# Another layout in DRAM for the score operands of two attention layers, and another order in the first one's opening

## The chip, the cores and the metric

The program runs on one core of a Trainium2 chip. Its engines are TensorE (PE, with its weight loads as PEld), VectorE (DVE), ScalarE (ACT), GpSimd (POOL) and SyncE (SP, which here only issues DMAs); each runs its own list of instructions in order, and they wait for one another on semaphores. The core has 16 DMA engines. The metric is the device time of one execution in microseconds; lower is better.

## The reference, cut to what matters

Eight batches of 256 tokens of width 256 pass through two pairs of layers, each a cross-attention with 16 heads of 16 dimensions and a mixture of experts.

```
x: (8, 256, 256)   ctx: (8, 256, 256)   mask: one row of 256 keys for each batch

x = x + attention0(layernorm(x), ctx, mask)   # q = xn Wq' + bq, k = ctx Wk' + bk, v = ctx Wv' + bv
                                              # score = q k', -1e9 where the mask is set; softmax over keys
                                              # (softmax v) Wo' + bo
x = x + mixture0(layernorm(x))                # 4 experts, the best one for each token, gelu
x = x + attention1(layernorm(x), ctx)         # no biases, score / 4; a list of pairs of 64 x 64 blocks, softmax within
                                              # each pair, results of a query block added up; Wo'
x = x + mixture1(layernorm(x))                # 8 experts, the best two for each token, relu, layer norm at the end
```

## The kernel before, in words

The program is written out by hand, engine by engine: each engine's block issues its instructions in the order of the code, and nothing reorders them later. It has four phases: a dense attention (to about 300 us), a mixture, a sparse attention (from 514.9 us to about 770) and a mixture. The change is in the two attentions.

An attention works batch by batch in steps 0 to 7. In step i TensorE makes the transposed scores of batch i (L1059), ACT their exponentials (L719), POOL multiplies by the counts of the mask (L477) and TensorE forms the outputs (L1086). In the same step the scores of batch i+1 are made once more in the other orientation (L1036, in the dense layer with an added row of floors, L1039), so that DVE can take each query's maximum (L801), and batch i+2 is projected, split and stored. An opening does the last two jobs for batches 0 and 1 ahead of step 0.

Scores are computed in bf16 from numbers split in three: q and k become a high, a middle and a low part (`a_parts`; ACT makes `high` and `middle`, DVE in the dense layer and POOL in the sparse one `rest` and `low`). A head's 16 dimensions have to stand in six slots of 16 partitions, 96 in all, so that one matmul of 96 rows adds the six products that matter. This turn goes through DRAM: SP writes the three parts (`parts<-a_parts`: `store_part` L404 in the opening, `store_parts` L365 in a step), waits for the transfer, and reads them back as a stack into `a_qs` and `a_ks` (`stack_first` L411, `stack` L376). A stack is cut in a low half (heads 0 to 7) and a high half (8 to 15); only the k stack of batch 0 is read whole. The slots of q hold the parts 0, 0, 1, 0, 2, 1 and those of k 0, 1, 0, 2, 0, 1.

```
sp.dma_start(dst[slot * DK:(slot + 1) * DK, heads, :],
             c.parts_dram[n, part].rearrange("(h d) q -> d h q", d=DK)[:, heads, :]).then_inc(done, 16)
```

Behind the 96 partitions of `a_qs` lie the max rows: the negative maxima, turned by TensorE (L1047), split by DVE (L808, L810) and moved there by SP (`max_rows`, L387). TensorE's L1059 needs them. All these transfers are in SP's queue, q1.

The dense opening also prepares small items: the transposed output weights, the floors of the masked keys (`turn_floor`, `sum_floor`, `allowed`, `unseen`), and the kept rows (`spread_keep` on TensorE, `kept_in` L652 on ACT). SP sends `unseen` to DRAM (L442, L448) and the three-way split output bias `bo` (made by DVE in L928 to L936) to the row where TensorE uses it (L446). DVE also takes the layer norm statistics of the tokens in four groups (`take`, `deviations`, L854 to L859 and L94 to L100; ACT's `root`, L619, between them). Group 2 has four tiles of 128 tokens and group 3 eight.

Of the kernel before, what the change touches and what calls it, by code (L numbers as in the profile page):

```python
# [22 lines left out]
ALU = mybir.AluOpType  # L23
# [12 lines left out]
Q_PART = (0, 0, 1, 0, 2, 1)  # L36
K_PART = (0, 1, 0, 2, 0, 1)
# [33 lines left out]
class Core:  # L71
    pass

# [165 lines left out]
def attention(nc, c, ins, layer):  # L239
# [9 lines left out]
    with ExitStack() as st:  # L249
# [49 lines left out]
        def stacked(b):  # L299

            return 2 * SLOTS * 16 * b - SLOTS * 16
# [45 lines left out]
        def _(sp):  # L347
# [10 lines left out]
            def store_parts(b):  # L358
                left, ready = counts(stacked(b), b + 1)
                if later(b):  # L360
                    sp.wait_ge(s["stack_lo"], left)
                    sp.wait_ge(s["stack_hi"], left)
                for n, (split, stored) in enumerate((("q_parts", "q_sent"), ("k_parts", "k_sent"))):
                    sp.wait_ge(s[split], ready)
                    sp.dma_start(c.parts_dram[n].rearrange("a (t p) q -> p a t q", p=P), parts[n][:, :, :, :]).then_inc(s[stored], 16)  # L365

            def stack(b, p, half):

                read, sent = counts(H * (b - 2) + (half + 1) * H // 2, 16 * (b + 1))
# [3 lines left out]
                for n, (dst, order, stored) in enumerate(((qs[p], Q_PART, "q_sent"), (ks[p], K_PART, "k_sent"))):  # L373
                    sp.wait_ge(s[stored], sent)
                    for slot, part in enumerate(order):
                        sp.dma_start(dst[slot * DK:(slot + 1) * DK, heads, :],  # L376
                                     c.parts_dram[n, part].rearrange("(h d) q -> d h q", d=DK)[:, heads, :]).then_inc(done, 16)
# [24 lines left out]
            def store_part(b, n):  # L402
                sp.wait_ge(s[("q_parts", "k_parts")[n]], b + 1)
                sp.dma_start(c.parts_dram[n].rearrange("a (t p) q -> p a t q", p=P), parts[n][:, :, :, :]  # L404
                             ).then_inc(s[("q_sent", "k_sent")[n]], 16)

            def stack_first(n, heads, done):
                dst, order, stored = ((qs[0], Q_PART, "q_sent"), (ks[0], K_PART, "k_sent"))[n]
                sp.wait_ge(s[stored], 16)
                for slot, part in enumerate(order):  # L410
                    sp.dma_start(dst[slot * DK:(slot + 1) * DK, heads, :],  # L411
                                 c.parts_dram[n, part].rearrange("(h d) q -> d h q", d=DK)[:, heads, :]).then_inc(s[done], 16)
# [14 lines left out]
            stack_first(1, slice(0, H), "k_first")  # L427
            if sparse:
                fetch(2)
            store_part(0, 0)  # L430
# [6 lines left out]
            sp.wait_ge(s["k_first"], SLOTS * 16)  # L437
            store_parts(1)
            stack(1, 1, 0)
            if not sparse:  # L440
                sp.wait_ge(s["item"], 4)
                sp.dma_start(c.unseen_dram[0:2].rearrange("(o b) k -> o (b k)", o=1), c.unseen[:, 0:2 * S]).then_inc(s["unseen_out"], 16)  # L442
            max_rows(0, 0)
            if not sparse:
                sp.wait_ge(s["bo_step"], 5)
                sp.dma_start(c.bo3[:, :], bo_part).then_inc(s["bo_out"], 16)  # L446
                sp.wait_ge(s["item"], 16)
# [93 lines left out]
        def _(act):  # L541
# [29 lines left out]
            def high(b, n, src, ready, sent, done):  # L571
                act.wait_ge(ready, b + 1)
                if later(b):
                    act.wait_ge(sent, 16 * b)
                nc.scalar.copy(parts[n][:, 0], src[:, :, :]).then_inc(done, 1)
# [88 lines left out]
            if not sparse:  # L664
                c_first(0)
                x_first(0)
                floor_rows(0, 2 * QT)
                k_high(0)
                middle(0, 1, kf, s["k_rest"], s["k_mid"])
                high(0, 0, qf, s["qf"], s["q_sent"], s["q_hi"])  # L670
                c_first(1)
                x_first(1)
                middle(0, 0, qf, s["q_rest"], s["q_mid"])
                woT_in(0)
                allow(1, 0)
                allow(2, 1)
                unseen_in(3, 0)
                high(1, 0, qf, s["qf"], s["q_sent"], s["q_hi"])
                middle(1, 0, qf, s["q_rest"], s["q_mid"])
                k_high(1)  # L680
                middle(1, 1, kf, s["k_rest"], s["k_mid"])
                root(2)
# [4 lines left out]
                act.wait_ge(s["keep"], 2)  # L687
                for g in range(1, 4):
                    kept_in(3 + g, g)
                floor_rows(2 * QT, NT)  # L690
                for b in range(2, B):
                    allow(5 + b, b)
                for g in range(1, 4):
                    unseen_in(12 + g, g)
                root(3)
# [18 lines left out]
            for i, p, has_max, has_prep in steps(act):  # L714
                for n in range(H):
# [40 lines left out]
        def _(dve):  # L756
# [103 lines left out]

            def deviations(n):
# [32 lines left out]
            else:  # L894
# [12 lines left out]
                q_low(0)  # L907
                q_out(1)
# [5 lines left out]
                k_low(1)  # L914
                dve.wait_ge(F["x_rest"], 16)
                take(2)
                deviations(2)
            if sparse:
                dve.wait_ge(s["mzero"], 1)
            for n in range(H):  # L920
                maximum(0, n)
            max_parts(0)
            take(3)
            deviations(3)
            if not sparse:
                dve.wait_ge(F["bo"], 16)
                bo, left = c.bo_row, c.bo_rest
                nc.vector.tensor_copy(bo_part[:, 0, :], bo).then_inc(s["bo_step"], 1)  # L928
                dve.wait_ge(s["bo_step"], 1)
                nc.vector.tensor_tensor(left, bo, bo_part[:, 0, :], ALU.subtract).then_inc(s["bo_step"], 1)  # L930
                dve.wait_ge(s["bo_step"], 2)
                nc.vector.tensor_copy(bo_part[:, 1, :], left).then_inc(s["bo_step"], 1)
                dve.wait_ge(s["bo_step"], 3)
                nc.vector.tensor_tensor(left, left, bo_part[:, 1, :], ALU.subtract).then_inc(s["bo_step"], 1)
                dve.wait_ge(s["bo_step"], 4)
                nc.vector.tensor_copy(bo_part[:, 2, :], left).then_inc(s["bo_step"], 1)  # L936
            for i, p, has_max, has_prep in steps(dve):
# [4 lines left out]
                for n in range(H):  # L942
# [5 lines left out]
                    if sparse:  # L948
                        if n >= 8:
                            invert(i, n // 4 - 2, n % 4)  # L950
                        elif later(i):
                            invert(i - 1, n // 4 + 2, n % 4)
                    elif n == LAST_OUTPUTS + 1 and later(i):
# [26 lines left out]
        def _(pe):  # L980
# [174 lines left out]
            if sparse:  # L1155
# [9 lines left out]
                pe.wait_ge(s["k_first"], SLOTS * 16)  # L1165
            else:
# [13 lines left out]
                sum_floor(3, 0)  # L1180
                pe.wait_ge(s["v"], 2)
                keys(1, 1)
                pe.wait_ge(s["k_first"], SLOTS * 16)
# [9 lines left out]
            if not sparse:  # L1193
                turn_floor(11, 6)
                turn_floor(12, 7)
                for g in range(1, 4):
                    sum_floor(12 + g, g)
# [796 lines left out]
```

## Time and profile before

| | us |
|---|---|
| median of 3 runs | 1026.71 (1021.74, 1026.71, 1027.05) |
| profiled execution, its own time | 1022.73 |
| its span | 1021.0 |
| PE busy | 831.7 (81%) |
| DVE busy | 645.3 (63%) |
| ACT busy | 457.2 (45%) |
| POOL busy | 424.6 (42%) |
| mean granted TensorE clock | 0.896 of full speed |
| dense opening, first scores to step 0 | 41.65 to 76.63 |
| sparse attention, start to first scores of step 0 in L1059 | 514.9 to 557.64 |

The span is cut off at its ends by what the profiler sees, so the execution's own time is 1.7 us longer. PE is at work in most of the span; the two stretches in the last rows are those in which it waits for parts, stacks, max rows or items.

### The profile page before, as it was taken

What the parts mean: (1) busy time and instruction counts of PE and PEld (TensorE: products, weight loads), DVE (VectorE), ACT (ScalarE), POOL (GpSimd) and SP (SyncE); (2) the same over time, 40 slices, a digit from 0 to 9 for tenths busy, and PEclk for the clock granted to TensorE, in tenths of its full rate; (3) what the DMA queues carried; (4) which work ended last, traced back from release to release, by engine and by line L of the source; (5) the groups of instructions that cost most, each with busy time, mean ns of one, the idle gap of its engine ahead of it and who ended that gap; (6) DMA issues with size and microseconds to landing.
All of it is one profiled execution on the core that took longest, in us unless ns stands there. A gap on an engine that the chain in (4) does not pass through costs nothing. (4 is left out here: it accounts for less than half of the span.)

```text
span 1021.0 us, 19967 instructions
## 1 busy us (share of the span) xinstructions
PE 831.7 (81%) x6406; PEld 628.1 (62%) x6407; DVE 645.3 (63%) x1350; ACT 457.2 (45%) x763; POOL 424.6 (42%) x412
## 2 busy tenths in 40 slices
PE   5448999999984869999955899999885639999954
PEld 4326656566542859999832566666553639999941
DVE  5456688887733632222258799999976756656657
ACT  4254434444341344444241666666562225555522
POOL 2104676656783022222121355556453015555522
PEclk9678999999997579999975999999997559999987
DMA  6604445445412201111066555554311202222235
GB/s 170 136 23 124 106 105 143 110 126 116 120 43 69 97 27 42 32 41 32 22 119 170 134 137 131 139 142 137 100 45 53 83 22 68 70 70 72 70 113 169
DMA packets 127715, 95.10 MB, mean 93 GB/s; under 512 B 15994, under 2 KB 120607, under 8 KB 127520
## 3 DMA queue, kind: packets, MB, share of 16 engines
q1 hardware_dynamic: 104976, 58.75, 23.3%
q10 hardware_dynamic: 17104, 20.25, 6.0%
q0 software_dynamic: 5568, 15.25, 5.0%
q8 instruction: 37, 0.61, 0.3%
q14 instruction: 30, 0.25, 0.1%
HBM read 66.88 MB, written 26.50 MB: 91 GB/s over the span
## 5 line engine op out<-in xcount | busy, mean ns | idle before, releaser
L719 ACT ACTIVATE a_pt<-ps 128x512 f32<-128x512 f32 x256 | 144.9, 598 | 162.5 <-PE ps L1059 146.0
L477 POOL TENSOR_TENSOR a_pt<-a_pt,a_counts 128x512 int32<-128x512 int32 x128 | 163.8, 1303 | 120.7 <-ACT a_pt L719 120.0
L801 DVE TENSOR_REDUCE a_m<-ps 128x2 f32<-128x512 f32 (+1 forms) x256 | 164.6, 680 | 53.7 <-PE ps L1039 35.7
L1036 PE MATMUL ps<-a_ks,a_qs 96*128 96x256 bf16 x512 | 115.1, 294 | 46.2 <-DVE a_m L801 21.8
L1839 PE MATMUL ps<-f_xsT,f_w 128*128 128x128 f32 x1232 | 150.8, 279 | 0.0
L1839 PEld LDWEIGHTS ps<-f_xsT,f_w 128*128 128x128 f32 x1232 | 146.2, 196 | 0.1
L1869 PE MATMUL ps<-w,f_hT 128*128 x616 | 142.8, 380 | 2.1 <-DVE f_y L1676 1.3
L1869 PEld LDWEIGHTS ps<-w,f_hT 128*128 128x128 f32 x616 | 112.6, 190 | 15.8 <-issue 2.9
L1649 DVE TENSOR_TENSOR f_hT<-ps,f_b 128x512 f32<-128x512 f32 (+1 forms) x58 | 50.2, 866 | 111.0 <-PE ps L1839 109.9
L830 DVE RECIPROCAL a_sums<-a_sums 128x128 f32<-128x128 f32 x128 | 112.8, 919 | 6.4 <-ACT a_out L606 6.4
L1059 PE MATMUL ps<-a_qs,a_ks 99*128 99x256 bf16 (+1 forms) x512 | 94.9, 277 | 18.3 <-ACT a_pt L719 11.0
L1036 PEld LDWEIGHTS ps<-a_ks,a_qs 96*128 96x128 bf16 x512 | 47.1, 101 | 94.5 <-DVE a_m L801 49.6
L1423 POOL DMA_INDIRECT f_xs<-normed,f_source x58 | 59.3, 1023 | 106.9 <-DVE f_source L1642 83.9
L1487 ACT COPY f_w<-w 128x1024 f32 (+1 forms) x58 | 76.6, 1325 | 26.7 <-issue 16.6
L1498 ACT ACTIVATE f_hT<-f_hT 128x512 f32<-128x512 f32 (+1 forms) x58 | 44.7, 770 | 88.8 <-DVE f_hT L1649 88.8
L1059 PEld LDWEIGHTS ps<-a_qs,a_ks 99*128 99x128 bf16 (+1 forms) x512 | 44.5, 99 | 52.6 <-ACT a_pt L719 22.8
L1086 PE MATMUL ps<-a_pt,a_vz 128*32 128x256 f32 x1024 | 70.9, 396 | 5.3 <-POOL a_pt L477 4.0
L1086 PE MATMUL ps<-a_pt,den_ones 128*32 128x256 f32 x1024 | 69.5, 390 | 0.0
L1039 PE MATMUL ps<-floor,identb 128*128 128x256 bf16 (+1 forms) x256 | 67.2, 291 | 0.0
L1438 POOL DMA_INDIRECT results<-f_y,f_target x39 | 40.1, 1027 | 57.4 <-DVE f_y L1676 57.4
L1438 POOL DMA_INDIRECT results<-y_carried,f_target x19 | 18.7, 986 | 104.3 <-DVE y_carried L1678 104.3
L485 POOL TENSOR_TENSOR a_sums<-a_sums,a_times 128x256 f32<-128x256 f32 x32 | 23.2, 726 | 91.9 <-DVE a_sums L830 91.7
(286 smaller groups left out, 1264.4 us busy)
## 6 DMA issues: line engine op xcount, KB each, us to landing
w<-in_L_ffn_W ACTq DMA_DIRECT2D x32, 512.0 KB, 4.1
parts<-a_parts SPq DMA_DIRECT2D x32, 384.0 KB, 3.0
a_qs<-parts SPq DMA_DIRECT2D x192, 64.0 KB, 2.8
a_ks<-parts SPq DMA_DIRECT2D x168, 64.0 KB, 2.9
normed<-f_xn SPq DMA_DIRECT2D x8, 512.0 KB, 3.3
w<-results SPq DMA_DIRECT2D x10, 256.0 KB, 6.5
ctx<-in_ctx SPq DMA_DIRECT2D x8, 256.0 KB, 3.3
ctx_carried<-in_ctx SPq DMA_DIRECT2D x8, 256.0 KB, 4.2
```

The costliest lines, as they stand in the source:

```text
L477: nc.gpsimd.tensor_tensor(bits, bits, counts[p][:, :], ALU.mult).then_inc(s["p"], 1)
L719: nc.scalar.activation(pt[:, n % PB, :], ps_st[:, n % 2, :], ACT.Exp).then_inc(s["p" if sparse else "exp"], 1)
L801: nc.vector.tensor_reduce(dst, src, AX.X, ALU.max).then_inc(s["max"], 1)
L830: nc.vector.reciprocal(quarter, quarter).then_inc(s["rec"], 1)
L1036: op = nc.tensor.matmul(ps_s[:, n % 2, t * S:(t + 1) * S], qs[p][0:SROWS, head(n), t * P:(t + 1) * P], ks[p][0:SROWS, head(n), :], start=T ...
L1039: op = nc.tensor.matmul(ps_s[:, n % 2, t * S:(t + 1) * S], c.identb[:, :], c.floor[:, bass.ds(QT * b + t, 1), :].rearrange("p o k -> p (o ...
L1059: op = nc.tensor.matmul(ps_st[:, n % 2, t * S:(t + 1) * S], ks[p][0:KROWS, head(n), t * P:(t + 1) * P], qs[p][0:KROWS, head(n), :], start= ...
L1086: op = nc.tensor.matmul(out, lhs, rhs, start=start, stop=stop, tile_position=(0, 32 * g), skip_group_check=not sparse)
L1423: nc.gpsimd.indirect_dma_start(out=xs[q][:, :], out_offset=None, in_=xn_dram[:, :], in_offset=bass.IndirectOffsetOnAxis(ap=source[:, j:j + ...
L1487: nc.scalar.copy(w1[p][:, :], c.w1[:, bass.ds(e * (KT * F), KT * F)]).then_inc(s["w1"], 1)
L1839: op = nc.tensor.matmul(ps_h[p][:, f * P:(f + 1) * P], w1[p][:, k * F + f * P:k * F + (f + 1) * P], xsT[p][:, k, :], start=k == 0, stop=k ...
L1869: op = nc.tensor.matmul(ps_y, hT[p][:, f, :], c.w2[:, bass.ds(e * (FT * D) + f * D, D)], start=f == 0, stop=f == FT - 1)
```

## The change

The DRAM tensor of parts changes its order from [which, part, 256 rows, query] to [which, part, dimension, head, query]. So one dimension of eight heads is a contiguous row of 4 KB instead of eight rows of 512 B. A store becomes three DMAs, one for each part, and a stack becomes three instead of six: slots 0 to 2, 3 and 4, and 5. For q these are parts 0, 1 and 2, read with a copy dimension of size 3, 2 and none; for k they are the parts 0 to 2, 0 and 1, and 0. The waits count 48 where they counted 16 or 96. This holds for both layers, and so does one change of order: the high half of batch 1's stacks is now issued in the opening, ahead of the first max rows, and no longer in step 0.

The rest is the dense opening's order alone. SP issues both stores before the k stack, and `unseen` behind that; `bo` goes before the max rows. On PE `spread_keep` moves ahead of the scores of batch 0, and the floor items stand one beside each of heads 7 to 15. On ACT the kept rows come between the parts of batch 1, and `root(2)` last. On DVE the bias split comes early, the statistics of group 2 behind the maxima, those of group 3 into step 0, with `root(3)` in head 12 of that step on ACT.

```diff
-Q_PART = (0, 0, 1, 0, 2, 1)
-K_PART = (0, 1, 0, 2, 0, 1)
+RUNS = ((0, 0, 3), (3, 1, 2), (5, 2, 1))
...
+def store_rows(eng, c, n, parts):
+    for a in range(3):
+        yield eng.dma_start(c.parts_dram[n, a].rearrange("d (t h) q -> h d t q", t=KT), parts[:, a])
+
+def stack_rows(eng, c, n, dst, heads):
+    for first, part, count in RUNS:
+        rows = dst[first * DK:(first + count) * DK, heads, :]
+        if n:
+            yield eng.dma_start(rows, c.parts_dram[1, 0:count, :, heads, :].rearrange("s d h q -> (s d) h q"))
+        else:
+            one = c.parts_dram[0, part, :, heads, :].unsqueeze(0)
+            yield eng.dma_start(rows, one.broadcast_to([count] + list(one.shape)[1:]))
...
             store_part(0, 1)
-            stack_first(1, slice(0, H), "k_first")
             if sparse:
+                stack_first(1, slice(0, H), "k_first")
                 fetch(2)
-            store_part(0, 0)
+                store_part(0, 0)
+            else:
+                store_part(0, 0)
+                stack_first(1, slice(0, H), "k_first")
+                sp.wait_ge(s["item"], 4)
+                sp.dma_start(c.unseen_dram[0:2].rearrange("(o b) k -> o (b k)", o=1), c.unseen[:, 0:2 * S]).then_inc(s["unseen_out"], 16)
...
             stack(1, 1, 0)
-            if not sparse:
-                sp.wait_ge(s["item"], 4)
-                sp.dma_start(c.unseen_dram[0:2].rearrange("(o b) k -> o (b k)", o=1), c.unseen[:, 0:2 * S]).then_inc(s["unseen_out"], 16)
-            max_rows(0, 0)
+            stack(1, 1, 1)
             if not sparse:
                 sp.wait_ge(s["bo_step"], 5)
                 sp.dma_start(c.bo3[:, :], bo_part).then_inc(s["bo_out"], 16)
+            max_rows(0, 0)
...
-                if has_max:
+                if has_max and later(i):
                     stack(i + 1, 1 - p, 1)
...
+                    if n == 12 and not sparse and not later(i):
+                        root(3)
...
             for n in range(H):
                 scores_q(0, 0, n)
-                if not sparse and n in (4, 5, 6):
-                    spread_keep(n, n - 3)
-                if not sparse and n in (9, 11, 13, 15):
-                    turn_floor((n + 5) // 2, (n - 5) // 2)
+                if not sparse and n >= 7:
+                    g, third = divmod(n - 4, 3)
+                    sum_floor(n, g) if third == 2 else turn_floor(n, 2 * g + third)
...
-    c.parts_dram = nc.dram_tensor("parts", [2, 3, D, S], BF16, kind="Internal").ap()
+    c.parts_dram = nc.dram_tensor("parts", [2, 3, DK, H, S], BF16, kind="Internal").ap()
```

SP's list in the dense opening, before, from the first store to the first batch of step 0 (`a_marks` are rows that pick a batch's mask, `w` holds `unseen` and the split bias, `a_mp` the max rows):

```order
L404 DMA parts<-a_parts 128x6x256
L411 DMA a_ks<-parts 16x16x256 x6
L404 DMA parts<-a_parts 128x6x256
L411 DMA a_qs<-parts 16x8x256 x12
...
L365 DMA parts<-a_parts 128x6x256 x2
L376 DMA a_qs<-parts 16x8x256 x6
L376 DMA a_ks<-parts 16x8x256 x6
L442 DMA unseen_keys<-w 1x512
L387 DMA a_qs<-a_mp 1x16x256 x2
L446 DMA bo<-w 3x1x256
```

And the same place now:

```order
L78 DMA parts<-a_parts 8x32x256 x6
L87 DMA a_ks<-parts 48x4096
L87 DMA a_ks<-parts 32x4096
L87 DMA a_ks<-parts 16x4096
L452 DMA unseen_keys<-w 1x512
L90 DMA a_qs<-parts 48x1x2048
L90 DMA a_qs<-parts 32x1x2048
L90 DMA a_qs<-parts 16x2048
...
L87 DMA a_ks<-parts 16x2048
L465 DMA bo<-w 3x1x256
L405 DMA a_qs<-a_mp 1x16x256 x2
```

The shapes are those of the side written. Both stores of batch 0 now stand together, `unseen` stands ahead of the q stacks, and the three DMAs of each half stack are there twice for q and twice for k of batch 1 ahead of `bo` and the max rows.

DVE's list in the dense opening, before, around the maxima of batch 0 (`a_m<-ps`):

```order
L343 TENSOR_TENSOR a_parts<-a_kf,a_parts 128x512
L854 BN_STATS stat<-x 128x6 x4
L857 BN_AGGR mv<-stat 128x2 x4
...
L801 TENSOR_REDUCE a_m<-ps 128x2 x16
L808 TENSOR_SCALAR a_mp<-ps 16x256
L810 SCALAR_TENSOR_TENSOR a_mp<-ps,a_mp 16x256
L854 BN_STATS stat<-x 128x6 x8
...
L928 CAST w<-w 1x256
```

And now:

```order
L355 TENSOR_TENSOR a_kf<-a_kf,a_parts 128x512
L824 TENSOR_REDUCE a_m<-ps 128x2 x2
L361 TENSOR_TENSOR a_parts<-a_kf,a_parts 128x512
L824 TENSOR_REDUCE a_m<-ps 128x2 x14
L831 TENSOR_SCALAR a_mp<-ps 16x256
L833 SCALAR_TENSOR_TENSOR a_mp<-ps,a_mp 16x256
L877 BN_STATS stat<-x 128x6 x4
L880 BN_AGGR mv<-stat 128x2 x4
```

The four statistics that stood ahead of the maxima now stand behind them, the eight have left the opening for step 0, and the bias split has left this place for one ahead of it.

## Rows read from the trace of the kernel before

**Rows 1.** TensorE's waits, 24 to 82 us: total us, times, longest

```profile
PE ps L1036 <- DMA a_qs<-parts: 9.2, 1, 9.2
PE ps L1152 <- ACT kept L652: 6.6, 1, 6.6
PE ps L1036 <- issue: 6.4, 1, 6.4
PE ps L1036 <- DVE a_m L801: 2.5, 1, 2.5
```

**Rows 2.** Timeline of the dense opening: start us, us, engine, line, operation, [idle before]

```profile
24.57 0.38 SPq L404 DMA_DIRECT2D parts<-a_parts  x1
26.13 0.69 DVE L343 TENSOR_TENSOR a_parts<-a_qf,a_parts 128x512 bf16<-128x512 f32 x1 [0.87 <-ACT a_parts L579]
27.34 2.79 SPq L411 DMA_DIRECT2D a_ks<-parts  x6
41.65 0.37 PE L1036 MATMUL ps<-a_ks,a_qs 96*128 96x256 bf16 x1 [9.15 <-DMA a_qs<-parts]
45.24 1.29 DVE L801 TENSOR_REDUCE a_m<-ps 128x2 f32<-128x512 f32 x2
53.86 0.29 SPq L442 DMA_DIRECT2D unseen_keys<-w  x1
68.10 2.69 DVE L854 BATCH_NORM_STATS2 stat<-x 128x6 f32<-128x256 f32 x8
71.94 1.28 ACT L719 ACT_TABLE_LOAD   x1
74.70 0.84 SPq L446 DMA_DIRECT2D bo<-w  x1
76.63 0.37 PE L1036 MATMUL ps<-a_ks,a_qs 96*128 96x256 bf16 x1 [6.35 <-issue]
```

**Rows 3.** DMA queues of the page: packets, MB, share of 16 engines

```profile
q1 hardware_dynamic: 104976, 58.75, 23.3%
q10 hardware_dynamic: 17104, 20.25, 6.0%
```

**Rows 4.** Windows: us, busy time of PE, PEld, DVE, ACT, POOL, PEclk, DMA share, GB/s

```profile
25.50:26.50 1.00, 0.41 (x6) 0.22 (x4) 0.37 (x1) 1.00 (x4) 0.00 (x0) 1.00 1.06 284
92.00:92.40 0.40, 0.40 (x5) 0.37 (x3) 0.00 (x0) 0.40 (x2) 0.00 (x0) 1.00 1.03 387
90.50:91.75 1.25, 1.25 (x12) 1.00 (x11) 0.00 (x0) 0.78 (x2) 0.94 (x1) 1.00 0.98 298
518.00:520.00 2.00, 0.40 (x1) 0.43 (x2) 1.49 (x3) 1.96 (x4) 0.49 (x2) 0.50 0.40 40
```

**Rows 5.** Timeline of a dense step and the next one's start

```profile
109.97 0.28 PE L1036 MATMUL ps<-a_ks,a_qs 96*128 96x256 bf16 x1
131.73 0.38 SPq L365 DMA_DIRECT2D parts<-a_parts  x1
141.00 0.28 PE L1036 MATMUL ps<-a_ks,a_qs 96*128 96x256 bf16 x1
```

**Rows 6.** Timeline of the sparse opening

```profile
519.19 0.38 SPq L404 DMA_DIRECT2D parts<-a_parts  x1
523.66 2.79 SPq L411 DMA_DIRECT2D a_ks<-parts  x6
529.76 0.38 SPq L404 DMA_DIRECT2D parts<-a_parts  x1
557.64 0.61 PE L1059 MATMUL ps<-a_qs,a_ks 104*128 104x256 bf16 x2 [2.79 <-DMA a_qs<-a_mp]
```

**Rows 7.** Timeline of two sparse steps

```profile
585.47 0.39 PE L1059 MATMUL ps<-a_qs,a_ks 104*128 104x256 bf16 x2 [1.64 <-DMA a_qs<-a_mp]
598.96 1.52 SPq L365 DMA_DIRECT2D parts<-a_parts  x2
612.47 0.39 PE L1059 MATMUL ps<-a_qs,a_ks 104*128 104x256 bf16 x2
```

More of the change, by code:

```diff
@@ L364, in store_parts @@
                     sp.wait_ge(s[split], ready)
-                    sp.dma_start(c.parts_dram[n].rearrange("a (t p) q -> p a t q", p=P), parts[n][:, :, :, :]).then_inc(s[stored], 16)
+                    for dma in store_rows(sp, c, n, parts[n]):
+                        dma.then_inc(s[stored], 16)
             def stack(b, p, half):
-                read, sent = counts(H * (b - 2) + (half + 1) * H // 2, 16 * (b + 1))
+                read, sent = counts(H * (b - 2) + (half + 1) * H // 2, 48 * (b + 1))
                 heads, done = slice(half * H // 2, (half + 1) * H // 2), s["stack_hi" if half else "stack_lo"]
@@ L372, in stack @@
                     sp.wait_ge(s["st_ps"], read)
-                for n, (dst, order, stored) in enumerate(((qs[p], Q_PART, "q_sent"), (ks[p], K_PART, "k_sent"))):
+                for n, (dst, stored) in enumerate(((qs[p], "q_sent"), (ks[p], "k_sent"))):
                     sp.wait_ge(s[stored], sent)
-                    for slot, part in enumerate(order):
-                        sp.dma_start(dst[slot * DK:(slot + 1) * DK, heads, :],
-                                     c.parts_dram[n, part].rearrange("(h d) q -> d h q", d=DK)[:, heads, :]).then_inc(done, 16)
+                    for dma in stack_rows(sp, c, n, dst, heads):
+                        dma.then_inc(done, 16)
             def max_rows(b, p):
@@ L403, in store_part @@
                 sp.wait_ge(s[("q_parts", "k_parts")[n]], b + 1)
-                sp.dma_start(c.parts_dram[n].rearrange("a (t p) q -> p a t q", p=P), parts[n][:, :, :, :]
-                             ).then_inc(s[("q_sent", "k_sent")[n]], 16)
+                for dma in store_rows(sp, c, n, parts[n]):
+                    dma.then_inc(s[("q_sent", "k_sent")[n]], 16)
             def stack_first(n, heads, done):
[L408 to L412, printed above, removed]
+                dst, stored = ((qs[0], "q_sent"), (ks[0], "k_sent"))[n]
+                sp.wait_ge(s[stored], 48)
+                for dma in stack_rows(sp, c, n, dst, heads):
+                    dma.then_inc(s[done], 16)
             def mark_rows():
@@ L446, in _ @@
                 sp.dma_start(c.bo3[:, :], bo_part).then_inc(s["bo_out"], 16)
+            max_rows(0, 0)
+            if not sparse:
                 sp.wait_ge(s["item"], 16)
@@ L677, in _ @@
                 unseen_in(3, 0)
+                act.wait_ge(s["keep"], 2)
                 high(1, 0, qf, s["qf"], s["q_sent"], s["q_hi"])
+                kept_in(4, 1)
                 middle(1, 0, qf, s["q_rest"], s["q_mid"])
+                kept_in(5, 2)
                 k_high(1)
+                kept_in(6, 3)
                 middle(1, 1, kf, s["k_rest"], s["k_mid"])
-                root(2)
+                floor_rows(2 * QT, NT)
                 count_in(0, 0)
@@ L686, in _ @@
                 fall_in(1, 1)
-                act.wait_ge(s["keep"], 2)
                 for g in range(1, 4):
[L689 to L695, printed above, removed]
+                    allow(4 + 3 * g, 2 * g)
+                    allow(5 + 3 * g, 2 * g + 1)
+                    unseen_in(6 + 3 * g, g)
+                root(2)
             if sparse:
@@ L859, in take, with split_bias @@
                 nc.vector.tensor_scalar(c.mv[:, lo:hi, 1], c.mv[:, lo:hi, 1], LN_EPS, None, ALU.add).then_inc(s["eps"], 1)
+            def split_bias():
+                dve.wait_ge(F["bo"], 16)
+                bo, left = c.bo_row, c.bo_rest
+                nc.vector.tensor_copy(bo_part[:, 0, :], bo).then_inc(s["bo_step"], 1)
+                dve.wait_ge(s["bo_step"], 1)
+                nc.vector.tensor_tensor(left, bo, bo_part[:, 0, :], ALU.subtract).then_inc(s["bo_step"], 1)
+                dve.wait_ge(s["bo_step"], 2)
+                nc.vector.tensor_copy(bo_part[:, 1, :], left).then_inc(s["bo_step"], 1)
+                dve.wait_ge(s["bo_step"], 3)
+                nc.vector.tensor_tensor(left, left, bo_part[:, 1, :], ALU.subtract).then_inc(s["bo_step"], 1)
+                dve.wait_ge(s["bo_step"], 4)
+                nc.vector.tensor_copy(bo_part[:, 2, :], left).then_inc(s["bo_step"], 1)
             def deviations(n):
@@ L907, in _ @@
                 q_low(0)
+                split_bias()
                 q_out(1)
@@ L913, in _ @@
                 k_rest(1)
[L914 to L917, printed above, removed]
             if sparse:
@@ L921, in _ @@
                 maximum(0, n)
+                if n == 1 and not sparse:
+                    k_low(1)
             max_parts(0)
[L923 to L936, printed above, removed]
+            if sparse:
+                take(3)
+                deviations(3)
+            else:
+                dve.wait_ge(F["x_rest"], 16)
+                take(2)
+                deviations(2)
             for i, p, has_max, has_prep in steps(dve):
@@ L952, in _ @@
                             invert(i - 1, n // 4 + 2, n % 4)
+                    elif n == 10 and not later(i):
+                        take(3)
+                    elif n == 13 and not later(i):
+                        deviations(3)
                     elif n == LAST_OUTPUTS + 1 and later(i):
@@ L1164, in _ @@
                 pe.wait_ge(s["kf"], 2)
-                pe.wait_ge(s["k_first"], SLOTS * 16)
+                pe.wait_ge(s["k_first"], len(RUNS) * 16)
             else:
@@ L1180, in _ @@
                 sum_floor(3, 0)
+                spread_keep(4, 1)
+                spread_keep(5, 2)
                 pe.wait_ge(s["v"], 2)
                 keys(1, 1)
-                pe.wait_ge(s["k_first"], SLOTS * 16)
+                spread_keep(6, 3)
+                pe.wait_ge(s["k_first"], len(RUNS) * 16)
             for n in range(H):
                 scores_q(0, 0, n)
-                if not sparse and n in (4, 5, 6):
-                    spread_keep(n, n - 3)
-                if not sparse and n in (9, 11, 13, 15):
-                    turn_floor((n + 5) // 2, (n - 5) // 2)
+                if not sparse and n >= 7:
+                    g, third = divmod(n - 4, 3)
+                    sum_floor(n, g) if third == 2 else turn_floor(n, 2 * g + third)
             if not sparse:
@@ L1193, in _ @@
             if not sparse:
[L1194 to L1197, printed above, removed]
                 pe.wait_ge(s["item"], 16)
```

6 lines of the change are left out of this document (3 added, 3 removed).

## Prediction, made before the changed kernel ran

> **What bounds the kernel now.** I read the page first. TensorE (PE) is busy 81% of the span, and the change takes nothing off it; what it can move is TensorE's waiting, and only where the two attention layers run. So the second view was TensorE's waits in the dense opening, 24 to 82 us: four of them make up 24.7 us [rows 1]. The third was the timeline there [rows 2], which says what each wait hangs on. SP issues the k store at 24.57 and the six k stacks at 27.34; these hold SP for 2.79 us, so the q store goes out only behind them, the q stacks behind that, and the first scores start at 41.65 after 9.15 us of idle. Then DVE's first maximum comes at 45.24, since four statistics of the next tokens stand ahead of it (2.5 us of TensorE). The 6.6 us wait goes through ACT to a store of `unseen` that SP issues at 53.86, although its data is old. The 6.35 us wait that ends at 76.63 hangs on `bo`, which DVE splits behind 2.69 us of statistics and which SP sends at 74.70. Had these been the whole story, the new order would gain over 20 us. The fourth view, the windows and queues [rows 3, 4], says what the new transfers cost, and there lies the case.
>
> **How wide a DMA is.** Each row moved is a packet, and each DMA adds one closing packet per DMA engine that it uses. Counted from the program, the 53 DMAs of q10 move 16,256 rows, all with an outer dimension that 16 divides: 16,256 + 53 x 16 = 17,104, exactly what the profile has [rows 3]. The 513 DMAs of q1 move 97,062 rows; with 16 engines each that were 105,270 packets, 294 more than the profile has. If a DMA uses the largest number up to 16 that divides the outer dimension of both sides, then the dense marks (two DMAs of 2 rows) lack 28, the sparse marks (two of 8) 16, the maxima of the sparse layer (16 of 4 rows) 192, three single-row transfers 45, and `bo` (3 rows) 13: 294. Narrow ones also share the low engines: while the two 8-row mark DMAs ran, the DMA share was 0.40 at 40 GB/s [rows 4], and the k store behind them landed 4.47 us after its issue (519.19 to 523.66 [rows 6]), against 2.77 us in the dense opening (24.57 to 27.34 [rows 2]).
>
> By that count the change makes transfers narrower. The store was one DMA of 128 partitions (16 engines, 48 rows of 512 B each); now it is three whose DRAM side begins with 8, so 8 engines move 96 rows each. The k stack was six DMAs of 16; now 48, 32 and 16 rows of 4 KB, all 16 wide. The q stack reads a part once and writes it three times, twice and once, with the copies outermost: 3, 2 and 16 engines. No row shows a DMA with repeated copies, so its width is the bet here. The Trainium skill ("DMA: Bandwidth & Descriptors", Rules for kernel authors) says that a leading broadcast of c copies confines a DMA to at most c engines; by it the q stack is that narrow, which no run here shows yet.
>
> Prices: 512 B rows moved at 284 GB/s over 16 engines [rows 4], 29 ns per row and engine; the mean of q1 is 36 (23.3% of 16 x 1021 us by 104,976 packets). I take 31. Rows of 4 KB ran at 387 GB/s in a good stretch (169 ns) and at 298 in a longer one (220 ns); I take 175, nearer the first because few engines would pull at once. A store's 2.77 us less 48 x 0.029 leaves 1.4 us, split into 1.0 ahead of the first row and 0.5 behind the last. So on engines 0 and 1 a store takes 96 x 0.031 = 3.0 us (before 1.4), half a q stack 33 x 0.175 = 5.8, half a k stack 6 x 0.175 = 1.05.
>
> **The change part by part.** *A, dense opening.* The k store's rows run from 25.6 to 28.6 and it lands at 29.0; the q parts are written at 26.13 + 0.69, so the q store follows on the same engines and lands at 32.0. The k stack (six rows of 8 KB, 2.1 us) is in front of the low q stack, which then ends at 33.6 + 5.8 + 0.5 = 39.9: 1.75 before 41.65. The statistics are out of DVE's way, `unseen` leaves at about 34 and the kept items need no wait, so the maxima of batch 0 end near 56 (16 of some 0.65 us, as in the row of 45.24, from about 41 with TensorE's items between, an estimate), and TensorE's own stalls there go; the split of `bo` lies in DVE's wait for the q store. But the next thing is late: the high q stack holds the low engines to 45.2, then come the marks (two DMAs, 32 rows of 512 B on engine 0, 1.0, and 0.6 of gaps), both stores of batch 1 (6.0) and, now ahead of the max rows and `bo`, both halves of its stacks (2 x 6.85). That is 45.2 + 1.6 + 6.0 + 13.7 + 0.5 = 67.0. `bo` (3 rows) and the max rows lie behind on the same engines, and step 0 waits for both. It starts at 67.0 instead of 76.63: -9.6. At 169/29 ns it is 65.4, at 220/36 ns 76.0, so -11 to -1.
>
> *B, statistics put into step 0.* Eight statistics of 2.69 us and their rest (about 1 us) now stand between maxima of step 0, and root(3) inside a run of exponentials brings two more table loads of 1.28 us [rows 2]. DVE and ACT have gaps there; +2 (0 to +5).
>
> *C, dense steps.* In a step that starts at 109.97 the k store is issued at 131.73 and the next step starts at 141.00 [rows 5]; its first eight heads need the low stack. New: 1.0 + 3.0 + 5.8 + 1.05 + 0.5 = 11.3 us from 131.73, 143.0. Of these 2.0 us I charge 1.3, because DVE, which comes to that step's first maximum later than TensorE to its scores, takes up some. Five such boundaries: +6.5 (0 by the low prices and that slack, +14 by the high).
>
> *D, sparse opening.* Here the order stays, except that the high half of batch 1's stacks moves ahead of the max rows. The q store is issued at 529.76 and lands at 534.2; the low stack 1.0 + 5.8 + 0.5 later at 541.5, the high at 547.3. Then, from 546.8, engine 0 carries its share of 1 MB of the rows that the first mixture returned (fetch(3), 2.7 us at 387 GB/s), two stores (6.0), two halves of both stacks (13.7) and the max rows' own turn (1.5, the 0.5 in it): about 571, where the trace has 557.64 [rows 6]. +13 (+11 to +21).
>
> *E, sparse steps.* The stores go out at 598.96 and the max rows are used at 612.47 [rows 7], 13.5 us later; one step earlier the same rows were waited for 1.64 us. New: 1.0 + 6.0 + 6.85 + 0.5 + 1.2 for the max rows = 15.6. That is 2.1 late. Steps without a wait have some of it to spare, and a step after a wait catches up some; I charge a good third, 0.75, in each of six, +4.5 (0 to +15).
>
> SP's issues fall from 26 to 18 per batch; what SP saves lies ahead of transfers that are late now, so I count 0. Sum: -9.6 + 2 + 6.5 + 13 + 4.5 = +16.4 on the profiled execution's own 1022.73 us (0.4% under the median, 1026.71): **1039 us**.
>
> **The rivals.** *All 16 engines carry the broadcast DMAs.* Then the low q stack lands at 33, everything for step 0 by 55, and TensorE and DVE alone set its start, near 53.5: A is -23, C and E nothing, D -1, B +2: 1001. For it speaks that no row shows a copy dimension; against it the exact 294. *The narrow DMAs are hidden.* Low prices (A -11), D at +11 with 2 caught up, the steps covered by their slack: C 0, E 0, B 0: about 1021, no change. Against it speak the 2.79 and 1.64 us waits for max rows in the sparse layer, which show no spare room. *The low engines saturate in the steps.* Engines 0 and 1 carry per batch 2 x 3.0 + 2 x 6.85 = 19.7 us of a 27 us step; from about 200 ns per 4 KB row the max rows of each sparse step are some 4 us late and nothing is caught up: A -6, B +3, C +10, D +17, E +15 = +39: 1062, slower than before at its worst point. For it speaks the slow stretch of 298 GB/s.
>
> **How the numbers follow.** Forecast with its own range 1028 to 1052: 0.57. All engines: 0.15. Hidden: 0.15. Saturated: 0.13. Half a per cent, 5 us, is about what a measurement tells here. The first rival is faster; of the hidden case 0.06 is faster, 0.08 the same; the forecast's low end gives 0.04 to the same. So faster 0.21, same 0.12, slower 0.67. The range takes in the first rival but its low end and the last to its middle: 1001 to 1062.
>
> **What would show it.** Right: q1 with 53,862 rows and 4,330 closing packets, 58,192 in all; a DMA share under 0.3 while q stacks land; first dense scores near 40, step 0 near 67, with TensorE waiting for `bo` or the max rows; the sparse layer's first L1059 matmul (there under a new line number) near 571. Wrong: 5,194 closing packets or more, q stacks landed in 2 us, step 0 before 56. A is wrong if TensorE still waits for the kept items; C if dense steps keep the 31.0 us from 109.97 to 141.00; E if sparse steps stay below 28.

## The result, and the profile after

The changed kernel takes 1104.67 us (median of 4 runs, 1102.03 to 1105.61) against 1026.53 for the kernel before in the same comparison: 1.0768 times as long, 95% interval 1.073 to 1.0806. The forecast was slower, 1039 us with a range to 1062; slower it is, by 78 us instead of 12. The profiled execution has a span of 1103.8 us, 82.8 more than before, at a mean granted clock of 0.863 instead of 0.896.

The queue q1 on the new page (packets, MB, share of 16 engines) answers to [rows 3]:

```profile
q1 hardware_dynamic: 58192, 58.73, 20.3%
```

58,192 packets are the number that the prediction named, to the last one: the transfers are as narrow as it said. TensorE's longest waits in attention over the whole span (total us, times, longest), for [rows 1]:

```profile
PE ps L1069 <- DMA a_ks<-parts: 54.9, 11, 6.2
PE ps L1069 <- DMA a_qs<-parts: 19.4, 2, 12.9
...
PE ps L1069 <- DMA bo<-w: 14.8, 1, 14.8
...
PE ps L1069 <- issue: 10.4, 1, 10.4
...
PE ps L1092 <- DMA a_qs<-a_mp: 5.8, 1, 5.8
```

The first wait is the new thing. It stands at the start of eleven steps of the two layers, and its name is that of the k stack, which lands last. (L1069 is the old L1036, L1092 the old L1059, L1119 the old L1086.)

TensorE's timeline at the places of the forecast (start us, us, engine, line, operation, [idle before]):

```profile
41.47 0.37 PE L1069 MATMUL ps<-a_ks,a_qs 96*128 96x256 bf16 x1 [6.45 <-DMA a_qs<-parts]
...
70.62 0.37 PE L1069 MATMUL ps<-a_ks,a_qs 96*128 96x256 bf16 x1 [14.82 <-DMA bo<-w]
...
103.10 0.61 PE L1092 MATMUL ps<-a_qs,a_ks 99*128 99x256 bf16 x2 [3.04 <-ACT a_pt L740]
...
107.22 0.40 PE L1069 MATMUL ps<-a_ks,a_qs 96*128 96x256 bf16 x1
...
143.47 0.39 PE L1069 MATMUL ps<-a_ks,a_qs 96*128 96x256 bf16 x1 [5.24 <-DMA a_ks<-parts]
...
182.06 0.39 PE L1069 MATMUL ps<-a_ks,a_qs 96*128 96x256 bf16 x1 [5.82 <-DMA a_ks<-parts]
...
295.07 0.39 PE L1069 MATMUL ps<-a_ks,a_qs 96*128 96x256 bf16 x1 [5.45 <-DMA a_ks<-parts]
...
547.70 2.45 PE L1056 MATMUL ps<-wT,cT_carried 128*128 128x256 f32 x8 [2.92 <-PEq L1945]
...
608.58 0.61 PE L1092 MATMUL ps<-a_qs,a_ks 104*128 104x256 bf16 x2 [5.80 <-DMA a_qs<-a_mp]
...
639.81 1.03 PE L1069 MATMUL ps<-a_ks,a_qs 96*128 96x256 bf16 x4 [6.20 <-DMA a_ks<-parts]
...
847.37 0.60 PE L1092 MATMUL ps<-a_qs,a_ks 104*128 104x256 bf16 x4
```

The same places in the kernel before that no group shows yet, the start of the step five behind the one of 109.97, the start of the sparse opening and the last transposed scores:

```profile
265.69 0.28 PE L1036 MATMUL ps<-a_ks,a_qs 96*128 96x256 bf16 x1
...
514.94 2.92 PE L1023 MATMUL ps<-wT,cT_carried 128*128 128x256 f32 x8 [2.93 <-PEq L1914]
...
766.30 0.60 PE L1059 MATMUL ps<-a_qs,a_ks 104*128 104x256 bf16 x4
```

The differences between these rows and those of [rows 2, 5, 6] split the 82.8 us:

| stage (term) | before, us | after, us | change | forecast |
|---|---|---|---|---|
| to step 0 of the dense layer (A) | 76.63 | 70.62 | -6.0 | -9.6 |
| step 0, to the first scores of step 1 (B) | 33.34 | 36.60 | +3.3 | +2 |
| five dense steps (C) | 155.72 | 187.85 | +32.1 | +6.5 |
| from there to the sparse opening | 249.25 | 252.63 | +3.4 | 0 |
| sparse opening (D) | 42.70 | 60.88 | +18.2 | +13 |
| sparse steps (E) | 208.66 | 238.79 | +30.1 | +4.5 |
| the rest | 254.70 | 256.43 | +1.7 | 0 |

So the two terms for the steps, C and E, hold 62 us of the 83. (Some expectations below take step 0 of the changed kernel to end at 109.77, the seventh score matmul of step 1, and so speak of 5.8 us lost in it; to the first one, at 107.22, it is 3.3.) The windows show what a dense step looks like (columns as in [rows 4]). The first row is of the kernel before:

```profile
141.00:172.26 31.26, 28.80 (x268) 18.98 (x269) 25.35 (x39) 13.70 (x25) 20.73 (x17) 1.00 0.51 121
```

The others are of the changed one:

```profile
143.47:182.06 38.59, 31.37 (x269) 20.75 (x269) 25.57 (x37) 13.90 (x25) 20.65 (x16) 0.90 0.37 97
143.47:150.00 6.53, 6.53 (x32) 4.80 (x33) 2.77 (x4) 1.76 (x3) 1.27 (x1) 0.52 0.13 50
...
182.06:188.60 6.54, 6.54 (x37) 4.93 (x38) 3.26 (x5) 1.77 (x3) 1.27 (x1) 0.60 0.13 50
...
135.00:136.00 1.00, 0.45 (x4) 0.14 (x4) 1.00 (x1) 1.00 (x3) 1.00 (x2) 1.00 0.93 143
```

The step is 7.3 us longer. 5.8 of that is the wait at its end, and TensorE is busy 2.6 us more with the same matmuls (31.37 against 28.80): behind the wait at 143.47 the granted clock is 0.52 for 6.5 us, the lower of the two levels of 1.2 and 2.4 GHz for nearly all of that time (behind the waits that end at 182.06, 220.12, 257.55 and 295.07 it is 0.60 to 0.64 over about as long). Less idle time elsewhere takes about 1 back. In those 6.5 us the DMA share is 0.13, that of two engines of 16, and 50 GB/s flow: the high q stack, alone. At 135 to 136, while the low k stack moves too, 15 of 16 engines are busy but only 143 GB/s flow.

### The profile page after: what moved, and what is told of

Same layout as the page of the kernel before. It is cut to its first block and busy times, and to the rows that moved or that the text cites. A ratio compares the mean times of both kernels' runs of the same rounds, so it can differ in the third digit from the quotient of the medians.

```text
span 1103.8 us, 19845 instructions
## 1 busy us (share of the span) xinstructions
PE 851.7 (77%) x6405; PEld 642.8 (58%) x6407; DVE 650.3 (59%) x1350; ACT 461.2 (42%) x765; POOL 424.7 (38%) x412
## 3 DMA queue, kind: packets, MB, share of 16 engines
q1 hardware_dynamic: 58192, 58.73, 20.3%
## 5 line engine op out<-in xcount | busy, mean ns | idle before, releaser
L1069 PE MATMUL ps<-a_ks,a_qs 96*128 96x256 bf16 x512 | 126.0, 316 | 113.8 <-DMA a_ks<-parts 54.9
L1069 PEld LDWEIGHTS ps<-a_ks,a_qs 96*128 96x128 bf16 x512 | 50.5, 108 | 167.0 <-issue 97.1
L1092 PE MATMUL ps<-a_qs,a_ks 99*128 99x256 bf16 (+1 forms) x512 | 98.9, 286 | 20.4 <-ACT a_pt L740 13.6
L1092 PEld LDWEIGHTS ps<-a_qs,a_ks 99*128 99x128 bf16 (+1 forms) x512 | 45.9, 101 | 55.9 <-ACT a_pt L740 25.1
L1119 PE MATMUL ps<-a_pt,a_vz 128*32 128x256 f32 x1024 | 71.7, 399 | 4.9 <-POOL a_pt L498 3.6
L1072 PE MATMUL ps<-floor,identb 128*128 128x256 bf16 (+1 forms) x256 | 73.6, 311 | 0.0
L1119 PE MATMUL ps<-a_pt,den_ones 128*32 128x256 f32 x1024 | 70.3, 394 | 0.0
```

Of the source, the lines that this page charges most:

```text
L1069: op = nc.tensor.matmul(ps_s[:, n % 2, t * S:(t + 1) * S], qs[p][0:SROWS, head(n), t * P:(t + 1) * P], ks[p][0:SROWS, head(n), :], start=T ...
L1072: op = nc.tensor.matmul(ps_s[:, n % 2, t * S:(t + 1) * S], c.identb[:, :], c.floor[:, bass.ds(QT * b + t, 1), :].rearrange("p o k -> p (o ...
L1092: op = nc.tensor.matmul(ps_st[:, n % 2, t * S:(t + 1) * S], ks[p][0:KROWS, head(n), t * P:(t + 1) * P], qs[p][0:KROWS, head(n), :], start= ...
L1119: op = nc.tensor.matmul(out, lhs, rhs, start=start, stop=stop, tile_position=(0, 32 * g), skip_group_check=not sparse)
```

## The experiments

The theory after the result: the q stacks run on three and two engines; each stack lands late, TensorE idles, its clock falls, and the next stores go out later still. Rivals: rows of 4 KB are slow however many engines carry them; or the new order is to blame.

| kernel | median us | ratio to before, 95% interval | sparse opening starts | sparse opening | sparse steps |
|---|---|---|---|---|---|
| before, after | 1026.53, 1104.67 | 1.0768 (1.073 to 1.0806) | 514.9, 547.7 | 42.7, 60.9 | 208.7, 238.8 |
| e1 six wide DMAs for q | 1011.91 | 0.9863 (0.9836 to 0.989) | 502.0 | 47.4 | 209.9 |
| e2 order alone | 1016.26 | 0.9915 (0.9881 to 0.9949) | 500.6 | 49.2 | 209.5 |
| e3 layout alone | 1113.87 | 1.0862 (1.0819 to 1.0905) | 565.1 | 55.3 | 236.6 |
| e4 e1, statistics back in the opening | 1014.47 | 0.9891 (0.9862 to 0.992) | 499.9 | 46.9 | 211.0 |
| e5 k stacks cut | 1064.12 | 1.0386 (1.034 to 1.0432) | 529.5 | 61.2 | 217.6 |
| e6 high half behind max rows | 1099.05 | 1.0714 (1.0674 to 1.0754) | 546.3 | 54.7 | 245.4 |
| e7 e1 and e6 | 1015.1 | 0.9895 (0.9859 to 0.9931) | 502.5 | 42.8 | 216.3 |
| e8 e7, `bo` and statistics early | 1011.51 | 0.986 (0.9824 to 0.9896) | 497.0 | 43.0 | 215.9 |
| e9 e8, sparse high half in step 0 | 1008.85 | 0.9856 (0.9826 to 0.9885) | 496.2 | 43.0 | 213.3 |
| e10 e8, sparse high half ahead | 1011.26 | 0.9899 (0.9865 to 0.9934) | 496.5 | 46.2 | 206.4 |

The last three columns are from one profiled execution each: the first sparse matmul (which sums up the dense layer and the first mixture), from there to the first L1092, from there to the last. These executions took 3 to 5 us more than the median in e1, e6 and e7 (1014.86, 1103.87, 1019.23) and 4.6 us less in e10 (1006.69), so a difference of some 5 us between two entries of a column shows little by itself.

**e1: q stacks on 16 engines.** Everything else stays as in the changed kernel.

```diff
-            one = c.parts_dram[0, part, :, heads, :].unsqueeze(0)
-            yield eng.dma_start(rows, one.broadcast_to([count] + list(one.shape)[1:]))
+            for copy in range(count):
+                yield eng.dma_start(rows[copy * DK:(copy + 1) * DK], c.parts_dram[0, part, :, heads, :])
```

> The changed kernel, but each q stack is six DMAs of 16 rows (16 engines) instead of three with the copies outermost. Theory (the q stacks are late because they run on 3 and 2 engines, and each late stack idles TensorE, whose clock then falls): the waits of 5 to 6 us for the stacks at the starts of steps go, dense steps return from 38.0 to 31.2 us and sparse ones to about 27.7; the dense opening starts step 0 near 58 instead of 70.6, step 0 keeps its 5.8 us of loss; about 1010 us (1003 to 1020). Rival 1 (rows of 4 KB are slow however many engines carry them, since while k stacks move they take 300 to 440 ns against 162 alone): waits of over 3 us per step stay, over 1060. Rival 2 (the new order, above all step 0, costs it): over 1060.

Its queue on the page, the window of a dense step (126.24 to 157.36), and TensorE's waits for stacks, `bo` and max rows over the whole span:

```profile
q1 hardware_dynamic: 60592, 58.74, 21.5%
```

```profile
126.24:157.36 31.12, 28.67 (x272) 18.98 (x269) 25.21 (x38) 13.70 (x25) 20.60 (x17) 1.00 0.43 120
```

```profile
PE ps L1069 <- DMA a_qs<-parts: 10.3, 2, 7.2
PE ps L1092 <- DMA a_qs<-a_mp: 7.7, 5, 4.4
PE ps L1069 <- DMA bo<-w: 4.1, 1, 4.1
PE ps L1069 <- DMA a_ks<-parts: 1.4, 1, 1.4
```

60,592 packets are 2,400 more: 32 half stacks with 6 x 16 closing packets instead of 3 + 2 + 16, 75 more each. The waits for the k stack are down from 54.9 us to 1.4, the clock in a dense step is full, its length is as before (31.1 us, against 31.3), and the whole is 93 us faster than the changed kernel and 1.4% faster than the kernel before. Rows of 4 KB and the new order are all still in it, so neither is the cause. The width of two of the three q DMAs is.

**e2: the order alone**, with the old layout, stores and stacks (the six slots stay in the order of the changed kernel).

```diff
+def store_rows(eng, c, n, parts):
+    yield eng.dma_start(c.parts_dram[n].rearrange("a (t p) q -> p a t q", p=P), parts[:, :, :, :])
...
+    for slot, part in enumerate((Q_PART, K_PART)[n]):
+        yield eng.dma_start(dst[slot * DK:(slot + 1) * DK, heads, :],
+                            c.parts_dram[n, part].rearrange("(h d) q -> d h q", d=DK)[:, heads, :])
```

> The changed kernel with the old layout in DRAM, its one store and its six DMAs of 16 x 8 rows of 512 B for a stack; only the order is new. Theory: dense steps 31.2, no wait for stacks; step 0 starts near 62; with 5.8 lost in step 0 about 1014 (1006 to 1022). Rival 1 expects the same here. Rival 2 (order): over 1060.

It came out at 1016.26 us, 0.85% faster than the kernel before. Step 0 started at 60.84. The order is worth having, and is not the cause of the loss. Against it e1 shows what wide rows of 4 KB bring: step 0 at 56.87. In the total the two are some 4 us apart, with intervals that just overlap.

**e3: the layout alone**, in the old order.

> The kernel before with the new layout, stores and stacks; the order is the old one. Theory and rival 1: the steps lose what they lose in the changed kernel, dense 38.0, sparse up by 4 to 6, the openings gain nothing: 1090 to 1115. Rival 2: under 1040.

A window of a dense step of it, and its longest waits:

```profile
161.84:199.46 37.62, 30.75 (x268) 20.30 (x269) 25.56 (x37) 13.81 (x25) 20.67 (x16) 0.91 0.36 100
```

```profile
PE ps L1053 <- DMA a_ks<-parts: 58.6, 13, 5.9
PE ps L1053 <- DMA a_qs<-parts: 27.9, 2, 14.9
```

The steps lose what they lose in the changed kernel, at the same fallen clock. At 1113.87 it is 9 us slower than the changed kernel, which is what the new order gives back there.

**e4: the statistics of group 3 and `root(3)` back in the dense opening**, on top of e1 (`take(3)`, `deviations(3)` behind `deviations(2)`; `root(3)` behind `root(2)`).

> As the run with six wide DMAs for a q stack, and the statistics of group 3 with their table loads are back in the dense opening, behind those of group 2. Theory: step 0 is 33.3 instead of 39 us long, and the opening hides them in its wait for the stacks or loses up to 4: 1 to 6 us faster than that run, about 1006. If they have no cover in the opening: the same as that run or slower.

No gain: 1014.47 against 1011.91, and the ratios overlap. Step 0 began at 55.77, but its maxima then waited for DVE, which was at the statistics, as TensorE's timeline shows:

```profile
55.77 0.27 PE L1066 MATMUL ps<-a_ks,a_qs 96*128 96x256 bf16 x1 [3.66 <-DMA bo<-w]
...
62.23 0.40 PE L1066 MATMUL ps<-a_ks,a_qs 96*128 96x256 bf16 x1 [4.91 <-DVE a_m L823]
```

In the kernel before they stood ahead of the split of `bo` and so in TensorE's wait of 6.35 us for it [rows 2]. Neither place tried since hides them: step 0 takes 38.2 us here and 38.3 in e1.

**e5: the k stacks cut to one head from batch 2 on.** The scores then use k of an older batch; this part of the computation is left out. All DMAs and waits stay.

```diff
-            yield eng.dma_start(rows, c.parts_dram[1, 0:count, :, heads, :].rearrange("s d h q -> (s d) h q"))
+            few = slice(heads.start, heads.start + 1) if short else heads
+            yield eng.dma_start(dst[first * DK:(first + count) * DK, few, :], c.parts_dram[1, 0:count, :, few, :].rearrange("s d h q -> (s d) h q"))
```

> The changed kernel, but from batch 2 on the k stacks move only the first of their eight heads (rows of 512 B instead of 4 KB; the scores then use k of an older batch, so this part of the computation is left out). All DMAs and waits stay. Theory with contention (q rows that take 162 ns alone take 300 to 440 while the k rows of the same stack move on all 16 engines, and that is what made the stacks later than the sum): the low stack lands near 140 in the step of 109.77, the waits of 5 to 6 us fall below 1.5, dense steps are 31 to 33 us, 1040 to 1060. Rival (the two or three engines alone explain it, the rows' price does not hang on k): only the six k rows per half go, waits stay above 4 us, 1085 to 1100.

Neither side is right as it stands. The total is 1064.12, 40 us less than the changed kernel, just above the theory's range; the waits fell to half but not below 1.5, as the starts of two dense steps in the timeline and the window between them show:

```profile
140.74 0.28 PE L1070 MATMUL ps<-a_ks,a_qs 96*128 96x256 bf16 x1 [3.03 <-DMA a_ks<-parts]
...
175.28 0.28 PE L1070 MATMUL ps<-a_ks,a_qs 96*128 96x256 bf16 x1 [2.85 <-DMA a_ks<-parts]
```

```profile
140.74:175.28 34.54, 29.95 (x268) 20.05 (x269) 25.46 (x37) 13.80 (x25) 20.67 (x16) 0.95 0.30 88
```

So the k rows make about half of the loss in the five dense steps (170.7 us, against 187.9 in the changed kernel and 155.7 before) and some 70% in the sparse ones (217.6, against 238.8 and 208.7). This run does not part the time of the k rows themselves on engines 0 and 1 from what they add to the time of the q rows. The narrow q stacks still make TensorE wait 2.2 to 3.0 us at the starts of five dense steps. A shorter wait also lets the clock fall less: 0.95 instead of 0.90, and 29.95 us busy instead of 31.37.

**e6: the high half of batch 1 behind `bo` and the max rows**, in the changed kernel.

```diff
             stack(1, 1, 0)
-            stack(1, 1, 1)
...
             max_rows(0, 0)
+            stack(1, 1, 1)
```

> The changed kernel, with the high half of batch 1's stacks still in the opening but behind bo and the max rows, in both layers. Theory: bo and the max rows no longer wait for that half on the low engines; step 0 of the dense layer starts near 62 instead of 70.6, the wait of 5.8 us for max rows in the sparse opening goes; the steps stay as they are; 1088 to 1096. Rival (step 0 then waits for the high half as long as it waited for bo): 1100 to 1106.

At 1099.05 it lies between the two: step 0 started at 64.68, not 62, and the sparse opening was 6.2 us shorter, but the steps behind it took 6.6 us more. The dense layer shows the same: step 0 started 5.9 us earlier and lasted 40.8 us instead of 36.6.

**e7 to e10: towards a better kernel.** e7 is e1 with the edit of e6. e8 also sends `bo` behind the first unseen keys, takes the statistics of group 2 before the maxima and those of group 3 behind `max_parts(0)`, and has both roots on ACT ahead of step 0. e9 and e10 change the place of the sparse high half in e8.

> Six wide DMAs for a q stack, and the high half of batch 1 behind bo and the max rows. Theory: against the run with six wide DMAs alone the waits of 4.1 us for bo and of 4.4 us for the sparse max rows go: 1003 to 1008. Rival: the high half is then late in step 0, no gain, 1010 to 1015.

> As the run before it, with bo sent right behind the first unseen keys, the statistics of group 2 taken while DVE waits for the first scores and those of group 3 behind the maxima, both square roots on ACT ahead of step 0. Theory: step 0 loses its 5.8 us of statistics and table loads, and the start of step 0 hangs on the max rows alone: 997 to 1003. Rival (the statistics delay the maxima of step 0 as much): 1003 to 1008.

> The dense opening of the run called e8 (six wide DMAs for a q stack, bo early, statistics apart, high half behind the max rows); in the sparse layer the high half of batch 1 is back in step 0, behind the load, as in the kernel before. If the sparse steps were 6 us longer in e7 and e8 than in e1 because that half stood behind the max rows in the opening: the sparse layer takes 251 us from its first matmul to its last L1059 as before, 1002 to 1006. If its place is not the cause: 1009 to 1013 as e8.

> As e9, but in the sparse layer the high half stands ahead of the max rows, as in the changed kernel. The sparse layer takes 257 us as in e1; 1006 to 1010; slower than e9 by some 4 if the place in e9 is the better one.

They measure 0.9895, 0.986, 0.9856 and 0.9899; all their intervals overlap one another and that of e1. None came out in the range of its theory: e7 landed at the upper end of its rival, e8 above both sides, e9 just under the range for "its place is not the cause", e10 above its one range. What an opening gained, a later stage took in these executions: in e7 the sparse opening is 4.6 us shorter than in e1, and the sparse steps 6.4 us longer. Why the steps lengthen is not settled; e9 and e10, which differ in the place of that half alone, have 213.3 and 206.4 us of sparse steps and 43.0 and 46.2 of opening, but the execution of e10 was also the shortest of its four, and the two ratios overlap. e1, with one edit, is as good as any: about 1.4% faster than the kernel before and 8.4% faster than the changed one (0.9863 by 1.0768).

## Why the prediction was wrong in size

**How wide a DMA is: right.** The count of 58,192 is met to the packet, and so are the 2,400 closing packets that came with e1; with all 16 engines for the copies there would have been 864 more than 58,192. The sentence of the Trainium skill that the prediction cited ("DMA: Bandwidth & Descriptors", Rules for kernel authors: a leading broadcast of c copies confines a DMA to at most c engines) had no row then; now it has, the share of 0.13 while the high q stack lands, which is 2 engines of 16.

**A: the mechanism right, 3.6 us short.** The first scores came at 41.47 instead of 39.9, and step 0 at 70.62 instead of 67.0, after 14.82 us of waiting for `bo`, which lay behind both stacks as forecast. The kept items cost no wait any more, and DVE's statistics none ahead of the first maxima.

**B: right within its bounds,** +3.3 in 0 to +5. DVE's statistics cost no wait of their own that the rows show; ACT's square root and its two table loads hold up the exponentials, and TensorE waits 3.04 us for them at 103.10. ACT's timeline just before:

```profile
99.64 1.28 ACT L640 ACT_TABLE_LOAD   x1
100.93 0.21 ACT L640 ACTIVATE rstd<-mv 128x8 f32<-128x8 f32 x1
101.16 1.28 ACT L740 ACT_TABLE_LOAD   x1
```

**C and E: the steps that failed.** That narrow q stacks land late and TensorE waits for them at the starts of steps was right. For a dense step the prediction put 11.3 us from the k store's issue to the landing of the low stack, 2.0 late, and charged 1.3 in each of five; for a sparse step 15.6 us from the stores to the max rows, 2.1 late, and charged 0.75 in each of six. Measured were 6.4 for each of the five dense ones (32.1 / 5) and 5.0 for each of six sparse ones. The mis-sized term is the time that the stacks take behind the stores. A second term was put at nothing without a reason: the stores keep their old times, 131.73 and 598.96, in its sums, though a late step issues them later. SP's k stores of the steps of 107.22 and 143.47 (three DMAs each), and the stacks behind the second:

```profile
129.00 1.80 SPq L78 DMA_DIRECT2D parts<-a_parts  x3
...
167.06 1.80 SPq L78 DMA_DIRECT2D parts<-a_parts  x3
...
169.06 1.92 SPq L90 DMA_DIRECT2D a_qs<-parts  x3
171.67 1.24 SPq L87 DMA_DIRECT2D a_ks<-parts  x3
```

In the kernel before, the k store went out 21.8 us into its step, and the next step began 9.3 us later [rows 5]. The step of 107.22 began without a wait and sent its k store out after 21.8 us too, but the next step began 14.5 us behind that, at 143.47. The step of 143.47, behind its wait, sent it out after 23.6 us, and the next step began 15.0 us behind that. Over the five steps the second stretch takes 14.4 to 15.0 us, 5.3 more than before in the mean, and the store goes out 1.1 us later in the mean. So of the 32.1 us some 26 are stacks that land late and some 6 are stores that go out late.

First, the price of a row. The prediction took 175 ns for 4 KB. The packet records of q1 in the changed kernel, sorted by when they start (mean ns of a 4 KB packet and their number):

```
134 to 136 us, low q and k stacks together      398   x65
144 to 149 us, high q stack alone               162   x63
all of the execution                            259   x5888
```

Alone, a row is as cheap as taken; while the k stack moves too, it takes over twice as long. The sum had used one price for rows that run beside each other. In the sum, engines 0 and 1 carry 39 such rows of a low stack; at the mean of 259 ns these are 10.1 us instead of 6.85, and 11.3 becomes 14.6, an estimate that meets the measured 14.4 to 15.0. The store's own part held: the first 4 KB rows behind the k store of 129.00 start at 133.0, 4.0 us later, as in the sum. The price had been drawn towards the stretch of 387 GB/s [rows 4], but in that one 71 packets of 1 KB started and only 20 of 4 KB; the other, at 298 GB/s, held 4 KB rows alone. Rows in e1 average 247 ns too, and do no harm there, since an engine has 6 of them in half a q stack and not 33. What the rows contend for no run here tells; the Trainium skill ("SBUF — State Buffer", Door 1: The DMA port swizzle) says that a transfer's rate depends on how many of SBUF's ports its partitions reach, and these stacks go to 96 partitions, 16 to 48 at a time. No experiment changed the partitions.

Second, the clock and the late store. A wait of 5 to 6 us was not in the sum, and so neither was what follows it: TensorE at a granted 0.52 for 6.5 us, and 2.6 us more for the same matmuls. Most of that only shortens the wait at the step's end; what it costs is a k store that goes out later, by 1.8 us in the step of 143.47. In e5 the steps behind waits of 2.3 to 3.0 us send it out after 22.4 to 22.5 us, between 21.8 and 23.6. That the slow clock moves the store is read from these rows; no run held the clock up to show it alone.

E also had the wrong wait. A sparse step of the changed kernel, from its first transposed scores over the stores to the next ones:

```profile
640.63 0.64 PE L1092 MATMUL ps<-a_qs,a_ks 104*128 104x256 bf16 x2
...
655.23 3.75 SPq L78 DMA_DIRECT2D parts<-a_parts  x6
...
672.89 0.63 PE L1092 MATMUL ps<-a_qs,a_ks 104*128 104x256 bf16 x2
```

From the stores it is 17.7 us instead of 15.6 (13.5 before [rows 7]). But TensorE waits for the low stack, at L1069 (6.20 us at 639.81, and so in six sparse steps); the max rows make it wait once only, 5.8 us ahead of step 0, and not in the steps.

**D: right within its bounds,** +18.2 in +11 to +21, 5 us over the forecast.

**The rivals.** That all 16 engines carry the copies fell with the packet count, and that the narrow DMAs are hidden with the waits at eleven starts of steps. That the low engines saturate in the steps was the nearest. Its A, B and D, -6, +3 and +17, are close to what came (-6.0, +3.3, +18.2), but its C and E were +25 instead of 62, so it was priced 40 us too low, at 1062: its rows cost about 200 ns, and it had no later store.

## What to carry to other kernels

Before a DMA is merged into fewer, look at its outermost dimension on both sides: three DMAs on 3, 2 and 16 engines cost 93 us more here than six on 16. The packets of a queue, less the rows that the program moves, tell how many engines its DMAs use in sum. Where a transfer sets the start of a loop's step, price its rows by a stretch in which the same traffic runs beside them (259 ns here, and not 175). Then ask whether the wait slows the engine and so sends the next transfer out later (1.1 us in each dense step here).

## What the runs showed of the hardware

A 4 KB row took 162 ns when two engines' worth ran alone (50 GB/s in all, share 0.13), and some 400 ns while q and k stacks moved together (143 GB/s at share 0.93). That more busy engines moved fewer bytes for each had not been expected. Behind five waits of 5.2 to 5.8 us TensorE's granted clock lay at 0.52 to 0.64 over the next 6.5 us or so; with waits of 2 to 3 us, in e5, a whole step still averaged 0.95.
